# The second FFN of one of two graphs: dense over all experts, or on pairs sorted by expert into blocks of 128

### What does this kernel compute?

```python
def _L1_ffn_ref(x, gamma, beta, Wr, br, W1, b1, W2, b2):
    E, K, D, H = 8, 2, 128, 256
    xn = (x - mu) * jax.lax.rsqrt(var + EPS) * gamma + beta
    logits = jnp.einsum('bsd,de->bse', xn, Wr) + br
    top_vals, top_idx = jax.lax.top_k(logits, K)
    w = jax.nn.softmax(top_vals, axis=-1)
    w_full = jnp.einsum('bsk,bske->bse', w, jax.nn.one_hot(top_idx, E, dtype=w.dtype))
    for e in range(E):
        h = jax.nn.gelu(jnp.einsum('bsd,dh->bsh', xn, W1[e]) + b1[e], approximate=False)
        y_e = jnp.einsum('bsh,hd->bsd', h, W2[e]) + b2[e]
        y = y + y_e * w_full[..., e, None]
    return y

x = x + _L0_gnn_ref(_layernorm(x), adj, ...)
x = x + _L0_ffn_ref(_layernorm(x), ...)
x = x + _L1_gnn_ref(_layernorm(x), adj, nodemask, ...)
x = x + _L1_ffn_ref(_layernorm(x), ...)
```

### What was edited?

Graph A's second FFN runs on its 1,024 (token, expert) pairs, sorted by expert. Each expert's pairs start a new block of 128 rows, which makes at most 15 blocks. A product with a triangle of ones counts ranks, VectorE turns them into row numbers, and GpSimd scatters `xn` by them into a buffer in HBM with 8 indirect DMAs. VectorE copies both weights of each block's expert into SBUF buffers of 15 blocks. The rows are loaded back in 4 teams, turned, and go through their expert's weights in plain float32; the results are written to HBM, gathered by 8 indirect DMAs and added with the pair's weight. B's FFN stays dense, in units 47 to 62. The order of the calls on all engines is another, in the earlier stages too, and the constants for the scores are loaded by a DMA of their own.

```diff
+TOP = 2
+BLOCKS = (TOP * N + E1 * (P - 1)) // P
+TEAM = 4
+TEAMS = [range(b, min(b + TEAM, BLOCKS)) for b in range(0, BLOCKS, TEAM)]
 UNITS = ([("K", g, u, h) for g in range(G) for h in range(HALVES) for u in range(C0N)]
-         + [("F", g, u, None) for g in range(G) for u in range(C1N)])
+         + [("S", A, b, None) for b in range(BLOCKS)] + [("F", B, u, None) for u in range(C1N)])
...
@@ sync
+            eng.dma_start(by_block[0], warm[...]...to_broadcast([P, BLOCKS, D])).then_inc(cleared, 16)
+            eng.wait_ge(scattered, 16 * TOP * NT)
+            for k, team in enumerate(TEAMS):
+                at = slice(team[0], team[-1] + 1)
+                load(eng, rows_s[:, at], by_block[0][:, at], rows_in[k])
+            for k, team in enumerate(TEAMS):
+                at = slice(team[0], team[-1] + 1)
+                eng.wait_ge(ys_ok, k + 1)
+                eng.dma_start(by_block[1][:, at], ys[:, at]).then_inc(y_out, 16)
...
@@ gpsimd
+            def scatter(k):
+                need("cleared", cleared, 16)
+                need("slot_ok", slot_ok, 1)
+                for t in range(NT):
+                    eng.indirect_dma_start(sorted_x, bass.IndirectOffsetOnAxis(ap=slot[:, k, t:t + 1], axis=0),
+                                           xn[A][:, t, :], None).then_inc(scattered, 16)
+            def collect(k):
+                need("y_out", y_out, 16 * len(TEAMS))
+                for t in range(NT):
+                    eng.indirect_dma_start(mine[:, k, t, :], None, sorted_y,
+                                           bass.IndirectOffsetOnAxis(ap=slot[:, k, t:t + 1], axis=0)
+                                           ).then_inc(collected, 16)
...
             ratio(A)
             inv_std(2, B, 1)
+            scatter(0)
+            scatter(1)
             inv_std(3, B, 0)
             inv_std(3, B, 1)
             ratio(B)
+            collect(0)
+            collect(1)
...
@@ tensor
+                if kind == "S":
+                    need("xts_ok", xts_ok, u // TEAM + 1)
+                    need("weights_s_ok", weights_s_ok, u // TEAM + 1)
+                    for c in range(PER_E1):
+                        last = mm(up[n % 2][:, c * P:(c + 1) * P], up_s[:, u, c * P:(c + 1) * P],
+                                  xt_s[:, u * P:(u + 1) * P], start=True, stop=True)
+            def turn_sorted(k):
+                eng.wait_ge(rows_in[k], 16)
+                for i, b in enumerate(TEAMS[k]):
+                    last = nc.tensor.transpose(turned_s[:, i * P:(i + 1) * P], rows_s[:, b, :], col("ident"))
+            def down_sorted(n):
+                for c in range(PER_E1):
+                    last = mm(sums_s[k % 2][:, i * D:(i + 1) * D], hid[:, n % HELD, c * P:(c + 1) * P],
+                              dn_s[:, b, c * D:(c + 1) * D], ...)
...
+            turn(2, B, 0)
+            rank()
+            project1(B, 0)
+            turn(2, B, 1)
+            first_score(B)
+            project1(B, 1)
+            gather1(B, 0)
+            gather1(B, 1)
+            turn_weights1(A)
+            gather1(B, 2)
+            gather1(B, 3)
+            bias_products(A)
+            turn_sorted(0)
+            up_products(32)
+            turn_sorted(1)
+            turn(3, B, 0)
+            up_products(33)
+            turn(3, B, 1)
...
+            down_sorted(45)
+            turn_weights1(B)
+            up_products(48)
+            down_sorted(46)
...
@@ vector
+            def block_weights(k):
+                for b in TEAMS[k]:
+                    v.tensor_copy(up_s[:, b], raw_up[:, bass.ds(at_block[b], H1)])
+                    last = v.tensor_copy(dn_s[:, b], raw_dn[:, bass.ds(at_block[b], H1)])
+                last.then_inc(weights_s_ok, 1)
...
             best_two(A)
+            choices()
+            layer_stats(2, B, 1)
+            places()
+            normed(2, B, 1)
             two_weights(A)
+            block_experts()
...
+            accumulate(3)
+            combine(0)
+            accumulate(4)
+            accumulate(5)
+            combine(1)
+            accumulate(6)
```

More of the change, by code:

```diff
@@ L151, in build @@
         hid = sb("hid", [P, HELD, N])
+        step_i = sb("step_i", [P, P], I32)
+        before_me, everyone = sb("before_me", [P, P], BF16), sb("everyone", [P, P], BF16)
+        before_e = sb("before_e", [P, E1, E1])
+        levels = sb("levels", [P, NT])
+        chosen = sb("chosen", [P, NT * E1], BF16)
+        above = sb("above", [P, E1, NT])
+        blocks_of, base, end = (sb(n, [P, E1]) for n in ("blocks_of", "base", "end"))
+        earlier = sb("earlier", [P, E1, E1])
+        pos = sb("pos", [P, NT, E1])
+        place = sb("place", [P, TOP, NT, E1])
+        slot_f, slot = sb("slot_f", [P, TOP, NT]), sb("slot", [P, TOP, NT], U32)
+        passed = sb("passed", [P, BLOCKS, E1 - 1])
+        expert = sb("expert", [P, BLOCKS])
+        weights_at = sb("weights_at", [P, BLOCKS], I32)
+        is_expert = sb("is_expert", [P, BLOCKS, E1])
+        bias_of = sb("bias_of", [P, PER_E1, BLOCKS, E1])
+        bias_s = sb("bias_s", [P, PER_E1, BLOCKS])
+        second = sb("second", [P, NT])
+        rows_s = sgm[A][:, :, :].rearrange("p t n -> p (t n)")[:, 0:BLOCKS * D].rearrange("p (b d) -> p b d", d=D)
+        xt_s = adj[A][:, :, :].rearrange("p t n -> p (t n)")[:, 0:BLOCKS * P]
+        up_s, dn_s = (sb(n, [P, BLOCKS, H1]) for n in ("up_s", "dn_s"))
+        ys = sb("ys", [P, BLOCKS, D])
+        mine = sb("mine", [P, TOP, NT, D])
+        sorted_x, sorted_y = (nc.dram_tensor(n, (BLOCKS * P, D), F32, kind="Internal").ap()
+                              for n in ("sorted_x", "sorted_y"))
+        by_block = [d.rearrange("(b p) d -> p b d", p=P) for d in (sorted_x, sorted_y)]
         up = [ps(f"up{i}", [P, BANK]) for i in range(2)]
@@ L157, in build, with summed_in @@
         acc0 = [[w[:, h * BANK:h * BANK + HN].rearrange("p (t d) -> p t d", t=HT) for h in range(HALVES)] for w in wide]
-        acc1 = [[w[:, b * BANK:(b + 1) * BANK].rearrange("p (t d) -> p t d", t=NT) for b in range(2)] for w in wide]
+        acc1 = [wide[B][:, b * BANK:(b + 1) * BANK].rearrange("p (t d) -> p t d", t=NT) for b in range(2)]
         ending = up[ENDING % 2][:, :].rearrange("p (t d) -> p t d", t=NT)
-        def summed_in(g, e, t):
-            return ending[:, t] if g == UNITS[ENDING][1] and e == E1 - 1 and t >= HT else acc1[g][e % 2][:, t]
+        def summed_in(e, t):
+            return ending[:, t] if e == E1 - 1 and t >= HT else acc1[e % 2][:, t]
         tr = [ps(f"tr_{g}", [P, BANK]) for g in "ab"]
+        RANKS = NT * E1
+        ranks = tr[A][:, RANKS:RANKS + (NT + 1) * E1]
+        turned_s = wide[A][:, 0:BANK]
+        sums_s = [wide[A][:, BANK:2 * BANK], tr[A][:, :]]
         tr_b = [t[:, 0:BANK // 2].bitcast(BF16) for t in tr]
@@ L241, in _ @@
             load(eng, consts[:, :], consts_d[:, 0:CHOICE_N], choice_in)
+            load(eng, later[:, EARLY_N:SCORES_N], later_d[:, EARLY_N:SCORES_N], scores_in)
             load(eng, raw_0dn[:, :], w0dn_d, w0dn_in)
@@ L402, in up_products @@
                 at = part_of(n)[0]
+                if n == 1:
+                    need("scores_ok", scores_ok, 1)
                 if n >= 2:
@@ L439, in down0, with rank @@
                 last.then_inc(down_ps, 1)
+            def rank():
+                need("step_ok", step_ok, 2)
+                need("order_ok", order_ok, 1)
+                eng.wait_ge(chosen_ok, 1)
+                mm(ranks[:, 0:NT * E1], before_me[:, :], chosen[:, :], start=True, stop=False, skip_group_check=True)
+                for t in range(NT):
+                    at = chosen[:, t * E1:(t + 1) * E1].unsqueeze(1).to_broadcast([P, NT - t, E1])
+                    last = mm(ranks[:, (t + 1) * E1:].rearrange("p (r e) -> p r e", e=E1), everyone[:, :], at,
+                              start=False, stop=(t == NT - 1), skip_group_check=True)
+                last.then_inc(ranks_ps, 1)
+            def turn_sorted(k):
+                need("ident_in", ident_in, 16)
+                eng.wait_ge(rows_in[k], 16)
+                if k:
+                    need("xts_ok", xts_ok, k)
+                for i, b in enumerate(TEAMS[k]):
+                    last = nc.tensor.transpose(turned_s[:, i * P:(i + 1) * P], rows_s[:, b, :], col("ident"))
+                last.then_inc(turned_ps, 1)
+            def down_sorted(n):
+                b = UNITS[n][2]
+                k, i = b // TEAM, b % TEAM
+                need("weights_s_ok", weights_s_ok, k + 1)
+                need("hid_ok", hid_ok, n + 1)
+                need("biased", biased, 1)
+                if k >= 2:
+                    need("ys_ok", ys_ok, k - 1)
+                for c in range(PER_E1):
+                    last = mm(sums_s[k % 2][:, i * D:(i + 1) * D], hid[:, n % HELD, c * P:(c + 1) * P],
+                              dn_s[:, b, c * D:(c + 1) * D], start=(i == 0 and c == 0),
+                              stop=(c == PER_E1 - 1), skip_group_check=True)
```

(174 more changed lines are left out.)

384 lines of the change are left out of this document (199 added, 185 removed).

### Where does the old version spend its time?

How to read it: one execution, slowest core, us unless ns; L and a number is a source line. 1 busy time by engine, 2 the same in 40 slices (tenths; PEclk the granted TensorE clock), 3 DMA queues, 4 the chain that set the end, 5 groups by cost and what they waited for, 6 DMA issues and landing times.

```text
span 129.7 us, 2472 instructions; the slowest of 8 cores (127.1 to 129.7 us)
## 1 busy us (share of the span) xinstructions
PE 120.8 (93%) x900; PEld 109.6 (84%) x901; DVE 80.9 (62%) x338; ACT 64.8 (50%) x118; POOL 20.7 (16%) x41
## 2 busy tenths in 40 slices
PE   5689776999999999999999999999999999999991
PEld 2178556989999997999998979998999999999990
DVE  0726979639879567729888637639947665333342
ACT  4031432068835456832877459994652662446420
POOL 5301242742002320002340200000400200000000
PEclk9999998599999999999999999999999999999999
DMA  3889999910000000000000000000000110000002
GB/s 104 229 162 289 334 309 316 316 66 0 0 5 0 0 3 5 0 0 3 0 5 0 0 0 0 5 0 0 0 0 0 45 44 0 0 0 5 0 0 81
DMA packets 3035, 7.53 MB, mean 58 GB/s; under 512 B 464, under 2 KB 1744, under 8 KB 2768
## 3 DMA queue, kind: packets, MB, share of 16 engines
q1 hardware_dynamic: 2736, 7.12, 18.2%
q10 hardware_dynamic: 288, 0.26, 0.6%
HBM read 6.86 MB, written 0.52 MB: 57 GB/s over the span
## 4 chain that ended last, share of the span: by engine, by line
PE 80%; DMA 10%; SPq 6%; issue 1%; ACT 0%; DVE 0%; DVEq 0%; ACTq 0%
PE wide_a L450 11%; PE wide_b L450 11%; DMA adj_b<-in_adj 10%; PE up L327 10%; PE up L329 9%; PE up L328 9%; SPq L220 6%; PE wide_b L434 6%; PE wide_a L434 6%; PE wide_b L371 4%; PE wide_b L492 3%; PE wide_a L492 3%; PE up L423 3%; PE wide_a L477 1%; PE up L450 1%; PE wide_b L477 1%
## 5 line engine op out<-in xcount | busy, mean ns | idle before, releaser
L789 ACT ACTIVATE hid<-up,later 128x256 f32<-128x256 f32 (+1 forms) x64 | 36.2, 579 | 32.4 <-PE up L329 21.7
L450 PEld LDWEIGHTS wide_a<-raw_dn,hid 128*128 128x128 f32 x128 | 16.3, 192 | 1.3 <-issue 0.5
L450 PE MATMUL wide_a<-raw_dn,hid 128*128 128x128 f32 x128 | 17.0, 276 | 0.0
L450 PEld LDWEIGHTS wide_b<-raw_dn,hid 128*128 128x128 f32 x120 | 15.5, 191 | 1.2 <-issue 0.2
L1104 DVE SCALAR_TENSOR_TENSOR xs_b<-wide_b,wsel_b,xs_b 128x128 f32<-128x128 f32 x30 | 8.5, 344 | 12.2 <-PE wide_b L450 12.2
L450 PE MATMUL wide_b<-raw_dn,hid 128*128 128x128 f32 x120 | 16.0, 276 | 0.0
L1104 DVE SCALAR_TENSOR_TENSOR xs_a<-wide_a,wsel_a,xs_a 128x128 f32<-128x128 f32 x32 | 9.1, 344 | 6.5 <-PE wide_a L450 6.5
L273 POOL TENSOR_TENSOR rstd_a<-var_a,half 128x2 f32<-128x2 f32 x8 | 6.8, 844 | 33.3 <-DVE var_a L946 33.1
L273 POOL TENSOR_TENSOR rstd_b<-var_b,half 128x2 f32<-128x2 f32 x8 | 6.1, 763 | 36.6 <-DVE var_b L946 36.6
L434 PE MATMUL wide_b<-raw_0dn,hid 128*128 128x128 f32 x64 | 9.9, 278 | 0.0
L434 PE MATMUL wide_a<-raw_0dn,hid 128*128 128x128 f32 x64 | 9.9, 278 | 0.0
(11 more groups left out here) (228 smaller groups left out, 256.3 us busy)
## 6 DMA issues: line engine op xcount, KB each, us to landing
adj_a<-in_adj SPq DMA_DIRECT2D x2, 512.0 KB, 7.4
adj_b<-in_adj SPq DMA_DIRECT2D x2, 512.0 KB, 11.5
raw_up<-in_w1up SPq DMA_DIRECT2D x1, 1024.0 KB, 15.5
raw_dn<-in_w1dn SPq DMA_DIRECT2D x1, 1024.0 KB, 18.1
raw_0up<-in_w0up SPq DMA_DIRECT2D x1, 512.0 KB, 9.9
raw_0dn<-in_w0dn SPq DMA_DIRECT2D x1, 512.0 KB, 9.9
later<-in_later SPq DMA_DIRECT2D x1, 471.0 KB, 13.1
consts<-in_consts SPq DMA_DIRECT2D x1, 288.0 KB, 8.8
```

What stands on the lines that cost most here:

```text
L450: return mm(summed_in(g, u // PER_E1, t), hid[:, n % HELD, at], raw_dn[:, u * D:(u + 1) * D], start=start, stop=stop, skip_group_check=True)
L789: act(hid[:, n % HELD, at], up[n % 2][:, at], func, bias=col(bias, u, u + 1)).then_inc(hid_ok, 1)
```

### What were the times without the change?

| | |
|---|---|
| median of 3 runs | 129.62 us (129.6 to 129.71) |
| the profiled execution, slowest core | span 129.7 us (all cores: 127.1 to 129.7) |
| busy: TensorE, VectorE, ScalarE, GpSimd | 120.8, 80.9, 64.8, 20.7 us |
| chain that ended last | TensorE 80%, DMA 10%, SyncE's queue 6% |
| GpSimd's power for the norms (L273, 128x2) | 844 ns each for graph A |
| HBM read, written | 6.86 MB, 0.52 MB |

### Faster or slower?

Change in run time: +15.4%.

The changed kernel takes 149.67 us in the median of 4 runs (149.04 to 149.84), against 129.61 us: the ratio is 1.1536, 95% interval 1.15 to 1.1571. It is 20 us slower. The profiled execution of the changed kernel took 149.66 us, of which its slowest core spans 147.7 us, and the cores differ: 142.5 to 147.7 us on cores 0 to 3, 140.4 to 141.2 on cores 4 to 7. Before, the slowest core, core 0, spans 129.7 us; it ran late from the start, and the median of its cores is 127.8 us.

What follows compares the result with a forecast made beforehand. TensorE's work after A's routing plus its waits sets the end: about 11 us less work, but waiting for rows starts B's dense FFN near 101 against about 98 us, so some 2 to 3 us later: 132.5 us, between 126 and 141.

Steps and rivals of the forecast that it cites:

- B's graph stage: On TensorE until the sorted rows land: only some 7 us of work, as B's dense FFN stands behind the sorted blocks.
- 15 us of blocks: On TensorE from 83 us: fifteen sorted blocks, each 0.89 us of products and a transpose of 0.11 us, 15.0 us.
- 1.5 us of B's turn and routing: On TensorE, besides the blocks from 83 us: 1.5 us, then B's dense FFN near 101 us with its first waits.
- The rows: Through HBM after A's choice: row numbers by about 71 us, scatters, reload, the first team there at about 83 us.
- The scatters: On GpSimd from about 71 us: eight at about 1 us each, with 1.8 us to land, ending near 81 us.
- strongest way to the other side: If scatter takes half as long, the rows are there at 78 us and the kernel ends at 127 us.
- The clock: On TensorE: the idle stretch can also cost clock, which was 0.51 after the waits at 20 us.
- The gathers: After the sorted blocks: some 13 us of gathers, hidden under B's dense FFN.

### Why was the prediction wrong?

It forecast 132.5 us, between 126 and 141, and slower with a chance of 0.68. The kernel takes 149.67 us. The direction was right, the size far off: 3 us forecast, 20 us measured.

**The main cause.** Graph A's dense second FFN was not only work, it was the work that TensorE did while graph B's graph stage went step by step through TensorE, ScalarE, VectorE and GpSimd. The sorted blocks do not do this: they stand behind B's gathers in TensorE's fixed order, and their rows are first turned at 88 us. So B's stage ran bare. On the slowest core TensorE had 9 us less to do from A's routing to B's first dense product (25.7 instead of 34.8 us), but was idle for 14.1 us and lost 5.7 us to a lower clock, and the stretch grew from 34.8 to 45.5 us. The waits were for the choice of A (1.6 us), B's normalized tiles (5.2 us) and B's attention weights (5.8 us), and none for the sorted rows. Shown by runs: with the blocks' weight offsets fixed and all indirect DMAs made plain, the kernel still took 139.68 us against 129.98; with products of zeros in TensorE's waits as well it took 134.98 us; with the blocks put beside B's stage instead, on rows that wait for no transfer, 134.36 us, and there the stretch was down to 34.3 to 36.2 us.

**Where the 20 us are.** In medians over the cores of the profiled executions A's routing came at 64.8 instead of 62.6 us, and the stretch behind it took 45.9 instead of 34.8 us. The rest of the kernel took 36.6 instead of 30.1 us on the two slowest cores, and no longer than before on the four that did not stop. That is 2.2, 11.0 and 6.5 us, 19.7 together.

**B's graph stage, taken as some 7 us of TensorE work: the step that failed.** The prediction let TensorE wait for nothing but the rows, and from their landing at 83 us it ran 15 us of blocks and 1.5 us of B's turn and routing almost without a gap, so that B's dense FFN would start near 101 us. It started at 111.14 us. B's stage is a chain through four engines: its attention weights held TensorE until 82.64 us, the first turn of sorted rows stood behind B's gathers at 88.3 us, and B's last norm came at 93.94 us. From 88.3 us on it was 22.9 us: about 16 us of work, as forecast, 3.9 us of waits, 3.0 of them for that norm, and 2.7 us of missing clock.

**The rows, forecast for 83 us.** They too were late, at an estimated 87.7 us. The scatters began at 73.0 us instead of 71 and took 1.23 us each from start to start instead of 1, and the reload was issued at 84.64 us instead of 81. Where a first turn did wait for the rows (core 0, with the offsets fixed), it came 3.05 us after the reload's issue, and not 2; the estimate uses this. But nothing waited for the rows in the changed kernel: with eight plain stores instead of the scatters the reload went out 7.5 us earlier, and the kernel took 149.74 us, the same. Nor did it bring anything where the registers were out of the way: fixed addresses and plain gathers alone are worth 4.6 and 5.6 us, and with the plain stores added to both it was 10.0. So the prediction's strongest way to the other side, faster scatters, was none.

**VectorE's registers: a term that the sum lacked.** The block's weights are copied from an address in a register, and the 15 addresses were loaded on VectorE, right ahead of B's attention: 6.1 us on every core, 1.86 us for the load, and then one register after another from 76.5 to 80.4 us, 0.28 us each. With fixed addresses instead the kernel took 145.11 us, 4.6 us less, and the stretch shrank from 45.9 to 41.4 us. The Trainium skill, on its page "Runtime: NRT & Kernel Launch", section "Instruction fetch mechanics", puts a TENSOR_LOAD at some 200 ns per register even in bulk. In this trace, where the values come from SBUF, it is 124 ns (1857 ns for 15), and the operations that follow cost more than twice that.

**The clock, forecast as a risk and not in the sum.** The idle stretch left a granted clock of 0.50 to 0.75 in most windows from 70 to 100 us. Products of zeros in the waits, added to the kernel with fixed offsets and plain DMAs, kept it at 1.00 and brought 4.7 us back.

**The gathers, forecast to hide under B's dense FFN.** On four cores they did. On the cores of one die ScalarE, VectorE or both stopped for 3.1 to 7.3 us around the last of them, with their inputs there. With eight plain loads instead, no such stop came and the kernel took 144.05 us, 5.6 us less. What stopped the two engines is open. The profile lists a few packets of two instruction queues in both kernels, without saying when they moved. The Trainium skill, on the same page and in the same section, says that an engine fetches its instructions in 16 KiB blocks through a DMA queue of its own. That such a fetch was held up behind the gathers would fit, but no run here shows it.

**The earlier stages, put at nothing.** The change reorders the calls ahead of A's routing too, and the routing came 2.2 us later. No run put the old order back, so the cause is open.

The effects nearly add up. 4.6 us (registers) and 5.6 us (gathers) make the 10.0 us of the kernel with fixed offsets and plain DMAs, and the products of zeros bring 4.7 us more. That leaves 4.9 us over the kernel before, measured beside it at 130.13 us. The profiled executions put 2.8 us of them ahead of A's routing and 1.8 us into the stretch (36.6 instead of 34.8 us), where 10.6 us of waits (3.1 us idle and 7.5 us filled with zeros) stand against 9 us less work.

### What carries over to other kernels?

Before work is taken from the busiest engine, ask what it hides: if another stage's chain through several engines runs beside it, only the part above that chain's length is a gain, and the new work must be ready to stand in its place. Price a data-dependent address as queue time of the engine that loads it, and put the load where that engine has nothing urgent behind it. TensorE lost twice here, by its waits and by the lower clock that came with them, so count a wait with the slow stretch behind it.

### What did the runs show of the hardware?

- An indirect DMA of 128 rows of 512 bytes occupied GpSimd for 0.94 to 1.46 us, and the next began 1.21 us after it at the earliest; eight plain DMAs of the same size went out of SyncE's queue in 3.66 us.
- Loading 15 values into VectorE's registers stopped its queue for 6.1 us.
- Indirect gathers went with stops of 3.7 to 6.5 us on ScalarE and up to 7.4 us on VectorE, with inputs ready: on cores 0 to 3 in the changed kernel's profile (shorter on core 2), on cores 4 to 7 in those with fixed offsets and with plain stores; never with plain loads of the same bytes. With fixed offsets, ScalarE of cores 5, 6 and 7 also stopped for 5.2 to 5.4 us in the scatter stage.
- TensorE's granted clock fell to 0.50 after waits of 2 us with little work between them, and stayed at 1.00 in a kernel whose longest wait there was 0.7 us.
